# The convolution's first block as matmul passes instead of vector taps, and a new order of the work in each slot

**Profiler page.** The page is one execution under the profiler, slowest core; times in us unless marked ns, Lnnn a source line. Parts: engine busy times, 40 slices in busy tenths (PEclk is TensorE's granted clock), DMA queues, the critical chain, the costliest instruction groups (busy, mean ns, idle before and its releaser), DMA issues.

```text
span 638.0 us, 13876 instructions
## 1 busy us (share of the span) xinstructions
PE 546.5 (86%) x3457; PEld 452.1 (71%) x3457; DVE 444.5 (70%) x1657; ACT 360.4 (56%) x1013; POOL 267.7 (42%) x324
## 2 busy tenths in 40 slices
PE   5588888898998989978789999973599999999593
PEld 3467677776777877766467877763599999999441
DVE  3746868577776657768568999997366666666267
ACT  4767584848485674834446656641266556666234
POOL 2213323241314123322102666677266666676333
PEclk9889999889998789989989999995699999999797
DMA  9399999990000000000064111111222222222383
GB/s 271 115 256 172 182 179 186 172 188 19 0 18 1 2 17 2 17 1 17 18 173 142 44 36 44 40 39 56 56 66 72 66 74 69 69 69 65 111 210 100
DMA packets 76395, 54.78 MB, mean 86 GB/s; under 512 B 10524, under 2 KB 69408, under 8 KB 76184
## 3 DMA queue, kind: packets, MB, share of 16 engines
q1 hardware_dynamic: 70352, 43.39, 33.9%
q0 software_dynamic: 4320, 8.99, 4.2%
q10 hardware_dynamic: 1640, 1.45, 0.7%
HBM read 40.62 MB, written 31.58 MB: 113 GB/s over the span
## 4 chain that ended last, share of the span: by engine, by line
PE 40%; issue 34%; DVE 11%; POOL 10%; DMA 4%; ACT 1%; ACTq 1%; POOLq 0%; SPq 0%; DVEq 0%
PE bank L1852 11%; PE bank L1870 10%; PE bank L1722 3%; PE bank L1738 3%; POOL arena L279 2%; PE bank L1728 2%; POOL arena L291 1%; POOL queue L1277 1%; DMA arena<-in_conv_w 1%; PE bank L1843 1%; POOL arena L267 1%; POOL x L297 1%; PE bank L1713 1%; POOL arena L294 1%; DVE nmx L1485 1%
## 5 line engine op out<-in xcount | busy, mean ns | idle before, releaser
L284 POOL TENSOR_TENSOR arena<-arena,half_neg 128x1 f32<-128x1 f32 x32 | 17.6, 550 | 196.0 <-ACT arena L442 196.0
L1317 POOL DMA_INDIRECT results<-arena x71 | 75.7, 1067 | 55.0 <-ACT arena L1416 50.4
L1852 PE MATMUL bank<-front,arena 128*128 128x128 f32 x568 | 78.5, 282 | 1.1 <-issue 0.3
L1870 PE MATMUL bank<-h_all,front 128*128 x568 | 75.5, 276 | 0.1
L1277 POOL DMA_INDIRECT queue<-arena,pos x64 | 63.1, 985 | 28.5 <-issue 13.8
L1852 PEld LDWEIGHTS bank<-front,arena 128*128 128x128 f32 x568 | 70.6, 195 | 4.3 <-issue 3.1
L1870 PEld LDWEIGHTS bank<-h_all,front 128*128 128x128 f32 x568 | 69.4, 193 | 0.3 <-issue 0.3
L1635 DVE COPY arena<-arena 128x516 f32 x71 | 35.9, 506 | 42.5 <-PE bank L1852 34.6
L684 PE MATMUL bank<-h_hi,wc_hi 128*128 128x512 f32 x96 | 46.6, 486 | 15.5 <-ACT arena L436 15.5
L1410 ACT ACTIVATE front<-bank 128x128 f32<-128x128 f32 x71 | 19.7, 278 | 53.6 <-PE bank L1843 52.7
L1648 DVE TENSOR_SCALAR front<-bank,arena 128x128 f32<-128x128 f32 x142 | 42.8, 342 | 4.7 <-PE bank L1852 4.5
(11 more groups left out here) (282 smaller groups left out, 1498.1 us busy)
## 6 DMA issues: line engine op xcount, KB each, us to landing
queue<-in_pad_rows SPq DMA_DIRECT2D x8, 2178.0 KB, 33.1
arena<-queue SPq DMA_DIRECT2D x71, 66.0 KB, 1.9
rows<-mod_rows SPq DMA_DIRECT2D x8, 384.0 KB, 6.3
x_keep<-x SPq DMA_DIRECT2D x8, 256.0 KB, 2.3
arena<-in_w SPq DMA_DIRECT2D x1, 2048.0 KB, 8.8
h_all<-in_w SPq DMA_DIRECT2D x1, 2048.0 KB, 8.6
h_all<-results SPq DMA_DIRECT2D x8, 256.0 KB, 4.8
arena<-results SPq DMA_DIRECT2D x8, 256.0 KB, 5.1
```

What stands on the lines that cost most here:

```text
L1317: pool.indirect_dma_start(k.results, bass.IndirectOffsetOnAxis(ap=xg[:, c, D:D + 1].bitcast(I32), axis=0), yw[:, c, :], None).then_inc(S[f ...
L1852: mm = t_.matmul(bank[(2 if g < NG // 2 else 6) + p][:, g * P:g * P + P], wc[:, p, g * P:g * P + P], xt[:, p, :], start=True, stop=True)
L1870: mm = t_.matmul(bank[4 + p][:, 0:D], ht[:, p, g * P:g * P + P], w2[:, e, g, :], start=(g == 0), stop=(g == NG - 1))
```

**Timings so far.**

| | before |
|---|---|
| median of 3 runs (lowest to highest) | 641.08 us (640.45 to 641.96) |
| profiled execution: device time, span | 639.96 us, 638.0 us |
| mean granted TensorE clock, share of full | 0.929 |
| PE busy | 546.5 us (86%) |
| DVE busy | 444.5 us (70%) |
| ACT busy | 360.4 us (56%) |
| POOL busy | 267.7 us (42%) |
| load of the convolution's weights, share of the chain that ended last | 1% |

**Reference program.**

```
z, xBC, dt = split(x @ in_proj_w.T, [256, 256 + 512])     # also 4 values of dt a token
dt  = softplus(dt + dt_bias)
xBC = depthwise_conv(xBC, conv_w, taps=4, causal)         # 512 channels
xBC = silu(xBC + conv_b)
xs, B, C = split(xBC, [256, 256 + 128])
# for each head h: state = state * exp(-dt * exp(A_log)) + dt * xs * B ; y = state . C
y = (y + D * xs) * silu(z)
y = y * rsqrt(mean(y * y) + EPS) * norm_w
out = x + y @ out_proj_w.T
```

**Modification.** Block 0 of the convolution is made like the other three: its taps are folded into the weights (`wc_hi` and `wc_lo` are now 512 wide), and TensorE makes twelve passes for it at the end of slot 0. `flat`, `flat_leaves`, `tap` and the preparation of the taps are gone. The order of the work in a slot changes too. All four z projections stand before the recurrence's products in slot 0. The softplus of dt moves from slot 1 to slot 0 on ScalarE and VectorE, and the exponential of dt*A to the head of slot 1. On VectorE the product `mt` and the copy `ctot` come before `y1`, `nm1` comes later in slot 3, and the statistics of sequences 3 and later move from slot 2 to slots 0 and 1. On GpSimd the power `rs1` comes earlier in slot 2. A third buffer holds the last chunk's z.

```diff
-        wc_hi = sb("wc_hi", [P, NTAP, 3 * P], F32R); wc_lo = sb("wc_lo", [P, NTAP, 3 * P], F32R); wx_hi = sb("wx_hi", [P, P], F32R); wx_lo = sb("wx_lo", [P, P], F32R)
...
+        wc_hi = sb("wc_hi", [P, NTAP, SEQ], F32R); wc_lo = sb("wc_lo", [P, NTAP, SEQ], F32R)
...
+                g = b + 3
+                if 3 <= g < NB and c == 2:
...
+                    g_.tensor_tensor(rs1[:], ve1[:], half_neg[:], ALU.pow).then_inc(S["l1_rs"], 1)
...
-            act.dma_start(cw, a["conv_w"][:, :, P:]).then_inc(S["w_in1"], 16)
+            act.dma_start(cw, a["conv_w"]).then_inc(S["w_in1"], 16)
...
-            def flat_leaves(f):
-                n = ring["conv", f, 0]
...
-                    wait(act, "w_lo", NTAP + 2)
-                ac.activation(xc[:, f % 2, 0, :], bank[n % 2][:], ACT.Copy, scale=taps[:, NTAP - 1:NTAP])
-                wait(act, "s_tap", (NTAP - 1) * f)
-                ac.activation(raw[:, 3:3 + SEQ], bank[n % 2][:], ACT.Copy).then_inc(S["f_ev"], 1)
...
-                    z_leaves(f, 0)
-                    z_leaves(f, 1)
-                if front and c == 1:
...
-                    wait(act, "d_neg", f + 1)
-                    ac.activation(dte[:], dtn[:], ACT.Exp).then_inc(S["d_exp"], 1)
-                    wait(act, "d_exp", f + 1)
-                    ac.activation(dtl[:], dte[:], ACT.Ln, bias=1.0).then_inc(S["d_ln"], 1)
+                    for i in range(NC):
+                        z_leaves(f, i)
...
+                if front and c == 1:
...
+                    ac.activation(da48[:].rearrange("p (i w) -> p i w", i=3)[:, 0::2, :], dax[:].rearrange("p (o w) -> p o w", o=1).broadcast_to([P, 2, NC * NH]),
+                                  ACT.Exp).then_inc(S["d_da"], 1)
+                    ac.activation(early[:], ones[:, 0:1], ACT.Silu)
                 if between:
                     between()
...
                 if front and c == 0:
-                    z_leaves(f, 2)
-                    z_leaves(f, 3)
...
+                    wait(act, "d_neg", f + 1)
+                    ac.activation(dte[:], dtn[:], ACT.Exp).then_inc(S["d_exp"], 1)
+                    wait(act, "d_exp", f + 1)
+                    ac.activation(dtl[:], dte[:], ACT.Ln, bias=1.0).then_inc(S["d_ln"], 1)
...
-                if front and c == 0:
-                    flat_leaves(f)
-                if front and c == 2:
-                    wait(act, "s_tap", (NTAP - 1) * (f + 1))
-                    ac.activation(xc[:, f % 2, 0, :], xc[:, f % 2, 0, :], ACT.Silu, bias=conv_b[:, 0:1]).then_inc(S["x_tap"], 1)
-                if front and c:
+                if front:
...
-            def tap(f, j):
-                wait(dve, "f_ev", ring["conv", f, 0] + 1)
-                wait(dve, "s_tap", (NTAP - 1) * f + 2 - j)
-                v.scalar_tensor_tensor(out=xc[:, f % 2, 0, :], in0=raw[:, j:j + SEQ], scalar=taps[:, j:j + 1], in1=xc[:, f % 2, 0, :],
-                                       op0=ALU.mult, op1=ALU.add).then_inc(S["s_tap"], 1)
...
-                if front and c in (1, 2):
-                    tap(f, {1: 2, 2: 0}[c])
+                if chunk(s):
+                    wait(dve, "s_lt", s + 1)
+                    v.tensor_tensor(mt[:, s % 2, :].rearrange("p (h i) -> p h i", h=NH), lt[:, s % 2, :].rearrange("p (h i) -> p h i", h=NH),
+                                    bank[2][:, DI:DI + P].rearrange("p (o i) -> p o i", o=1).broadcast_to([P, NH, P]), ALU.mult).then_inc(S["s_mt"], 1)
...
+                if chunk(s) and c == 0:
...
+                    v.tensor_copy(ctot[:, b % 2].rearrange("p i w -> p (i w)"), bank[7][:, 384:416]).then_inc(S["o_r"], 1)
+                if front and c == 0:
...
+                    v.tensor_tensor(dtw[:].rearrange("p (k h) -> p k h", h=NH), dtr[:].rearrange("p (k h) -> p k h", h=NH),
+                                    dt_b[:].rearrange("p (o h) -> p o h", o=1).broadcast_to([P, NC, NH]), ALU.add).then_inc(S["d_raw"], 1)
+                if front and c == 0:
+                    wait(dve, "d_raw", f + 1)
...
                 t = s - 1
                 if chunk(t) and t % NC:
                     wait(dve, "s_ymm", t + 1)
...
                     at = (t % NC) * NH
                     v.tensor_tensor(hv(y1[:]), hv(bank[5][:, DI:2 * DI]), bc3(ctot[:, (t // NC) % 2, 0, at:at + NH], NH, HD), ALU.mult).then_inc(S["s_y1"], 1)
-                if chunk(s):
-                    wait(dve, "s_lt", s + 1)
-                    v.tensor_tensor(mt[:, s % 2, :].rearrange("p (h i) -> p h i", h=NH), lt[:, s % 2, :].rearrange("p (h i) -> p h i", h=NH),
-                                    bank[2][:, DI:DI + P].rearrange("p (o i) -> p o i", o=1).broadcast_to([P, NH, P]), ALU.mult).then_inc(S["s_mt"], 1)
+                if gl < NB and c == 3:
...
+                        v.tensor_tensor(yz[:, t % 2, 0:DI], bank[5][:, 0:DI], z_rows(tb, tc), ALU.mult).then_inc(S["s_yz"], 1)
+                norm = ({2: (0, 1, 2, 3)} if gl < 3 else {0: (0, 1), 1: (2, 3)}).get(c, ()) if gl < NB else ()
+                if norm:
                     wait(dve, "x_in0" if gl == 0 else "x_in1" if gl == 1 else "x_in2", 16)
                     wait(dve, "l1_ag", NC * gl)
-                    for i in range(NC):
+                    for i in norm:
                         v.bn_stats(st1[:, i, :], x[:, gl * NC + i, :]).then_inc(S["l1_st"], 1)
...
-                if front and c == 1:
-                    tap(f, 1)
...
-            def flat(f):
-                n = ring["conv", f, 0]
...
-                split3(bank[n % 2][:], wx_hi[:], wx_lo[:], h_hi[:, f % 2, 3:3 + SEQ], h_lo[:, f % 2, 3:3 + SEQ], True, True).then_inc(S["f_mm"], 1)
-
-            def conv(f, c, some):
+            def conv(f, c, taps):
                 n = ring["conv", f, c]
...
-                at = slice((c - 1) * P, c * P)
-                for j in some:
-                    mm = split3(bank[n % 2][:], wc_hi[:, j, at], wc_lo[:, j, at],
+                wait(pe, "w_lo", NTAP + 1)
+                for j in taps:
+                    mm = split3(bank[n % 2][:], wc_hi[:, j, c * P:c * P + P], wc_lo[:, j, c * P:c * P + P],
                                 h_hi[:, f % 2, j:j + SEQ], h_lo[:, f % 2, j:j + SEQ], j == 0, j == NTAP - 1)
-                if some[-1] == NTAP - 1:
...
+                if front and c == 0:
+                    z(f, 0)
+                    z(f, 1)
                 if s in turned:
...
                 if front and c == 0:
-                    z(f, 0)
-                    z(f, 1)
+                    z(f, 2)
+                    z(f, 3)
...
-                    if front and c == 0:
-                        z(f, 2)
-                        z(f, 3)
...
-                if front and c == 0:
-                    flat(f)
-                if front and c:
-                    conv(f, c, (2, 3))
+                if front:
+                    conv(f, c, (2, 3) if c else (0, 1, 2, 3))
                 if between:
```

More of the change, by code:

```diff
@@ L210, in hv, with z_rows @@
             return ap.rearrange("p (h o) -> p h o", h=NH)
+        def z_rows(f, i):
+            return zs[:, f % 2, i, :] if i + 1 < NC else zs_last[:, f % 3, :]
         def over_rows(ap, n):
@@ L279, in body @@
                     g_.tensor_tensor(rs2[:, t % 2, :], ve2[:], half_neg[:, 0:1], ALU.pow).then_inc(S["l2_rs"], 1)
+                g = b + 3
+                if 3 <= g < NB and c == 2:
+                    wait(pool, "l1_ve", g + 1)
+                    wait(pool, "l1_nm", g)
+                    wait(pool, "l1_xn", g)
+                    g_.tensor_tensor(rs1[:], ve1[:], half_neg[:], ALU.pow).then_inc(S["l1_rs"], 1)
                 t = s - 1
@@ L299, in body @@
                 g = b + 3
-                if g < NB and c == 2:
+                if g < min(3, NB) and c == 2:
                     wait(pool, "l1_ve", g + 1)
@@ L328, in z_leaves @@
                     wait(act, "w_mul", NTAP)
-                    wait(act, "w_lo", 2)
-                if f >= 2:
-                    wait(act, "s_yz", NC * (f - 2) + i + 1)
+                ago = 2 if i + 1 < NC else 3
+                if f >= ago:
+                    wait(act, "s_yz", NC * (f - ago) + i + 1)
                 ac.activation(dtr[:, i * NH:i * NH + NH], bank[n % 2][:, DI:DI + NH], ACT.Copy)
-                ac.activation(zs[:, f % 2, i, :], bank[n % 2][:, 0:DI], ACT.Silu).then_inc(S["f_ev"], 1)
-            def flat_leaves(f):
-                n = ring["conv", f, 0]
[L337 to L342, removed]
-                    wait(act, "w_lo", NTAP + 2)
-                ac.activation(xc[:, f % 2, 0, :], bank[n % 2][:], ACT.Copy, scale=taps[:, NTAP - 1:NTAP])
-                wait(act, "s_tap", (NTAP - 1) * f)
-                ac.activation(raw[:, 3:3 + SEQ], bank[n % 2][:], ACT.Copy).then_inc(S["f_ev"], 1)
+                ac.activation(z_rows(f, i), bank[n % 2][:, 0:DI], ACT.Silu).then_inc(S["f_ev"], 1)
             def body(s, b, c, between=None):
@@ L383, in body @@
```

(74 more changed lines are left out.)

46 lines of the change are left out of this document (18 added, 28 removed).

**Estimate beforehand.** TensorE was taken to bound the mixer: 3.5 us saved a sequence against 2.1 added, about 10 us over seven sequences, less about 4 us for a longer start, gave 6 us less: 635 us, between 620 and 652.

**After the run.** Faster: a run takes 2.9% less time than it did.

| | before | after |
|---|---|---|
| median (lowest to highest) | 640.84 us of 4 runs (640.45 to 641.96) | 621.50 us of 4 runs (620.18 to 625.28) |
| ratio, 95% interval | 1 | 0.9705 (0.9658 to 0.9752) |
| profiled execution: device time, span | 639.96 us, 638.0 us | 620.36 us, 618.5 us |
| mean granted TensorE clock, share of full | 0.929 | 0.952 |
| PE busy | 546.5 us (86%) | 543.3 us (88%) |

In these runs the kernel got 3% faster, 19 us, where 6 were forecast. TensorE makes 64 matmuls more by the records and is nevertheless busy 3 us less. Later runs of the kernel before took 627.7 to 649.2 us, with a mean granted clock of 0.947 in the shortest and 0.909 in the longest, and the experiments' ratios are taken over the faster of them, whose means are 631 to 638 us, against which the 621.5 us would be a gain of 10 to 16 us (an estimate) and not of 19.

A forecast was written before the change was run, and what follows sets the result against it.

The forecast's parts named there:

- the right sign: Whole kernel: forecast 6 us less, with 58% for faster, 10% for the same and 32% for slower.
- TensorE's waits, seven sequences: Steady part: waits for ScalarE in slot 2 and smaller ones shrink, 1.3 and 1.0 us a sequence saved.
- work at the lower clock: Slot 2, behind the wait for block 1's bank: six passes at the lower clock, 1.2 us a sequence saved.
- nine passes a sequence: Slot 0: twelve passes in place of three add about 2.1 us a sequence, 3.9 at worst, all on TensorE's path.
- start: Start of the kernel: nine passes that nothing hides and a third more weights to load, about 4 us longer.
- That TensorE sets the time in the mixer: Mixer: the time is TensorE's, busy 18.65 us of 20 between 160 and 180 us; the rest are short waits.
- That the wait for block 1's eviction in slot 2 shrinks because the softplus leaves slot 1: Slot 2: the 1.8 us wait for ScalarE shrinks by 1.3 us as softplus and exponential spread over slots 0 and 1.
- That a fifth table load leaves some of it, about 0.5 us: ScalarE: block 0's Silu between logarithm and exponential adds a fifth table load, so 0.5 us of slot 2's wait stands.
- That the other waits shrink by about 1 us: Slot 3's 0.75 us wait and small ones before output and transposes shrink by perhaps 1 us together a sequence.

**Why the forecast had the right sign and a third of the size.**

The main cause of the 19 us is TensorE's granted clock. Over the seven middle sequences (from slot 0 of the first sequence in the recurrence to slot 0 of the last) it rose from 0.94 to 1.00 of full, and over the 33 us behind them from 0.90 to 1.00. There are two levels, and the lower is half, so 0.94 over 235 us means about 14 us lost and 0.90 over 33 us about 3 us: 17 of the 19.5 us between the two traces, an estimate from these figures. TensorE's waits in the seven sequences fell as well, from 23.1 to 11.4 us, but the nine extra passes a sequence take 14.5 us, more than that. The kernel before shows the same tie in its own runs, with no change of code: 627.7 us at a mean clock of 0.947, about 639 us at 0.926 to 0.929.

The clock rose because the change keeps TensorE at work. With the new order of the work alone, block 0 as before, the kernel took 628.05 us at a clock of 0.95 in the seven sequences. With the same order and block 0's three passes made four times over, to no use, it took 615.74 us at 1.00. And the whole change with block 0 made from one tap alone, nine passes a sequence fewer, took 634.24 us at 0.92.

The terms of the forecast for the seven sequences and around them, beside what the two traces show (us; less time is negative; the clock's share is the estimate above):

| term | forecast | measured |
|---|---|---|
| TensorE's waits, seven sequences | -16.1 | -11.7 |
| work at the lower clock | -8.4 | -14 |
| nine passes a sequence | +14.7 | +14.5 |
| not assigned to a cause | 0 | -4.3 |
| start | +4 | +0.2 |
| last sequence | 0 | -4.2 |
| sum | -6 | -19.5 |

Point by point:

- *That TensorE sets the time in the mixer* is half right. It is busy nine tenths of the time, and its own work comes to about 193 us of the seven sequences at the full clock. (Two kernels agree on this. In the kernel after it is 219.6 us less 11.4 of waits and 14.5 of added passes. With the new order, block 0 as before, and the exponential of dt*A behind the evictions that TensorE waits for, it is 206.1 us less 12.8 of waits.) But in slots 0 and 1 ScalarE is level with it. With one table load fewer the kernel after took 611.1 us, and with block 0 from one tap as well, nine passes a sequence fewer, 612.2 us.
- *That the nine passes cost 2.1 us a sequence, all on TensorE's path* is the step that failed most plainly. Their length is right: without them the wait at the end of slot 1 grew from 1.15 to 3.24 us, by 2.09. But in the new order they stand in front of a wait for ScalarE and fill it, so leaving them out saves nothing. The passes alone, in the old order, gave nothing either (642.7 us), since there the wait for block 1's eviction stayed, at 1.5 us.
- *That the wait for block 1's eviction in slot 2 shrinks because the softplus leaves slot 1* is right. It went, and with the softplus put back alone it returned at 1.6 us and the kernel took 627.7 us. *That a fifth table load leaves some of it, about 0.5 us*, was right in kind: the fifth load is there, and the rest of the wait is 1.15 us and stands at the end of slot 1, where TensorE waits for evictions that ScalarE makes behind the loads. Taking the fifth load out brought 611.1 us.
- *That the other waits shrink by about 1 us* was fair. All waits together fell by 11.7 us, 1.7 us a sequence; 2.3 had been counted. With the moves on VectorE and GpSimd alone undone the kernel took 633.8 us, so more may hang on them than the forecast gave. In the one traced execution 8.7 us were lost behind the seven sequences, at a clock of 0.73, and whether that low clock belongs to the moves is not shown.
- *That the low clock costs 1.2 us a sequence, the six passes behind one wait*, is the term that was mis-sized: it came to about 14 us in the seven sequences, 2.0 a sequence. The forecast priced the one low stretch that it had in its rows. The granted clock, read in steps of half a microsecond, shows 27 us at the lower level in that part of the kernel before. Half of it follows the waits of 1.78 us for block 1's eviction, behind four of the six. The other half begins in slot 0 of two sequences (at 137.7 and 209.4 us), behind waits for VectorE of 0.75 and 0.43 us, which the change removes too. Taken as the remainder, 235.1 us less 23.1 of waits and 193 of work, the loss would be 19 us; the 4 to 5 us by which that is more than 14 are not explained.
- *That the start gets 4 us longer* is wrong: the recurrence starts 0.2 us later. The nine passes are there, but block 2 of the first sequence, which waited 4.90 us for ScalarE before, waits 1.80 us. The 4.2 us of the last sequence had not been thought of.

So the sign was not luck, since waits and the lower clock behind them had been named as the gain; the size was missed on the clock, the start and the last sequence. The Trainium skill (TensorE: Matmul & The Clock Gate, What's actually happening) says that the engine's default state is the throttled one and that activity releases it. The run with useless passes agrees: 12 us less for more work. What in the waits decides whether the clock falls stays open. A wait of 1.73 us a sequence left it at full behind all six in one kernel (the fifth table load taken out, block 0 from one tap), while 1.78 us in the kernel before was followed by the lower level in four of six, 2.3 us with the new order alone in four of six, and 3.24 us in all six.

**What to carry to other kernels.**

Before pricing work that is added to an engine, look for the wait that follows it on the same engine. Here work in front of a wait for another engine cost nothing until the wait was used up, and on TensorE it even paid, through the clock (628.05 to 615.74 us). Take the granted clock by stage as a term of the sum of its own, not as a remark on one wait. When a filler makes a kernel faster, look for the engine it waits for: the same order without the nine passes took 610.0 us as soon as ScalarE made two of its table loads behind the evictions that were waited for, and 600.2 us when GpSimd took 1.05 us a slot off ScalarE as well.

**What the runs showed of the hardware that had not been expected.**

Adding 72 useless matmuls to the kernel with the new order and block 0 as before made it 12 us faster (628.05 to 615.74 us), and taking 72 out of the kernel after, with three of block 0's taps left out, made it 13 us slower (621.50 to 634.24 us). In both pairs the granted clock of the seven sequences moved with it, 0.95 to 1.00 and 1.00 to 0.92. The exponential and the logarithm of the softplus each had their own table load of 1.28 us in every kernel here (170.31 and 171.84 us in the timeline of ACT after). The Trainium skill (ScalarE: Activation LUTs, Table sets: the hidden batching unit) names a set that holds both; no run here shows it in use.
